# Layer 0 of a graph network: one bias matmul for four steps of the gate, and four scores taken together

### What does this kernel compute?

```python
feats = jnp.concatenate([edges, nodes[senders], nodes[receivers]], axis=-1)
h = jax.nn.relu(feats @ msg_w1 + msg_b1)          # 50000 x 256
h = h @ msg_w2 + msg_b2
msgs = h @ msg_w3 + msg_b3
g = jax.nn.relu(msgs @ ag_w1 + ag_b1)             # 50000 x 128
g = g @ ag_w2 + ag_b2
gate = (g @ ag_w3 + ag_b3)[:, 0]                  # one score for each edge
```

### What was edited?

The bias rows are kept four times side by side (3 x 512), so that one matmul lays the bias of four steps into a whole bank of PSUM; it is issued before the wait for the relu. The gate matmuls of two pairs then accumulate into that bank. The scores are taken once for two pairs, four instructions in a row, and `s_score` counts pairs of pairs. The load of the bias rows becomes 12 DMAs in place of 3.

```diff
             for n in range(3):
-                sp.dma_start(c.bg_parts[n:n + 1, :], c.bg_part[:, n, :]).then_inc(s_bias, 16)
-            sp.wait_ge(s_bias, 48)
+                for i in range(4):
+                    sp.dma_start(c.bg_parts[n:n + 1, i, :], c.bg_part[:, n, :]).then_inc(s_bias, 16)
+            sp.wait_ge(s_bias, 16 * 12)
...
-        gated = st.sb("gated", [P, 2, 2, D])
+        gated = st.sb("gated", [P, 2, 4, D])
...
             def gate_hidden(it, k):
                 q, s = it * PAIRS + k, k % 2
+                bank = p_gate[k // 2 % 2]
+                if s == 0:
+                    need(pe, s_score, it * (PAIRS // 2) + k // 2 - 1)
+                    nc.tensor.matmul(bank[:], c.ones_bf[0:3, :], c.bg_parts[:].rearrange("n a d -> n (a d)"),
+                                     start=True, stop=False, skip_group_check=True)
                 pe.wait_ge(s_hid_t, q + 1)
-                need(pe, s_score, q - 1)
                 for j in range(2):
-                    to = p_gate[s][:, j * P:(j + 1) * P]
-                    nc.tensor.matmul(to, c.ones_bf[0:3, :], c.bg_parts[:], start=True, stop=False)
+                    to = bank[:, (s * 2 + j) * P:(s * 2 + j + 1) * P]
                     for f in range(2):
                         last = nc.tensor.matmul(to, hid_t[:, s, f, j * P:(j + 1) * P], c.wg[:, f, :],
-                                                start=False, stop=(f == 1))
+                                                start=False, stop=(f == 1), skip_group_check=True)
                 last.then_inc(s_gmm, 1)
...
                 if messages:
+                    if s == 0:
+                        return
                     dve.wait_ge(s_gmm, q + 1)
-                    need(dve, s_score, q - 1)
-                    for j in range(2):
-                        ins = v.scalar_tensor_tensor(gated[:, s, j, :], p_gate[s][:, j * P:(j + 1) * P], 0.0,
+                    need(dve, s_score, it * (PAIRS // 2) + k // 2 - 1)
+                    for j in range(4):
+                        ins = v.scalar_tensor_tensor(gated[:, k // 2 % 2, j, :],
+                                                     p_gate[k // 2 % 2][:, j * P:(j + 1) * P], 0.0,
                                                      c.gate_w[:], ALU.max, ALU.mult,
-                                                     accum_out=c.score[:, bass.ds(q * 2 + j, 1)])
+                                                     accum_out=c.score[:, bass.ds(q * 2 - 2 + j, 1)])
                     ins.then_inc(s_score, 1)
...
-                dve.wait_ge(s_score, ITERS * PAIRS)
+                dve.wait_ge(s_score, ITERS * PAIRS // 2)
...
-            c.bg_parts = s9.sb("bg_parts", [3, D], BF16)
+            c.bg_parts = s9.sb("bg_parts", [3, 4, D], BF16)
```

### Where does the old version spend its time?

The page is one execution under the profiler, slowest core; times in us unless marked ns, Lnnn a source line. Parts: engine busy times, 40 slices in busy tenths (PEclk is TensorE's granted clock), DMA queues, the critical chain, the costliest instruction groups (busy, mean ns, idle before and its releaser), DMA issues. The chain is left out here.

```text
span 2479.1 us, 56422 instructions
## 1 busy us (share of the span) xinstructions
PE 1840.6 (74%) x11434; PEld 1468.9 (59%) x11435; DVE 1518.5 (61%) x4702; ACT 952.7 (38%) x2663; POOL 1279.9 (52%) x1385
## 2 busy tenths in 40 slices
PE   1208999999999959998666777766657677776773
PEld 1103888888888837777525666655542565665663
DVE  3715444444444469992356777777765667777775
ACT  0223333333333338882234444444423443444442
POOL 1322666656666500002037777777723777777771
PEclk9557999999999979999787655666758555556555
DMA  2233988889888838880045555555413444444441
GB/s 65 115 126 92 241 232 230 233 233 237 230 234 235 218 120 264 264 248 1 1 126 146 146 144 144 144 142 142 135 30 107 131 132 132 132 134 133 133 125 45
DMA packets 271845, 379.50 MB, mean 153 GB/s; under 512 B 101524, under 2 KB 171624, under 8 KB 270632
## 3 DMA queue, kind: packets, MB, share of 16 engines
q0 software_dynamic: 59904, 165.79, 26.2%
q1 hardware_dynamic: 179903, 146.56, 21.4%
q10 hardware_dynamic: 31929, 65.99, 7.1%
HBM read 287.34 MB, written 90.74 MB: 153 GB/s over the span
## 5 line engine op out<-in xcount | busy, mean ns | idle before, releaser
L1245 POOL DMA_INDIRECT edge_got<-gather_dram,edge_index x832 | 805.5, 968 | 290.7 <-issue 227.0
L1308 PE MATMUL edge_sum<-edge_got,edge_sum_hot 128*128 128x136 f32 (+1 forms) x1664 | 449.5, 419 | 241.5 <-DVE edge_got L1427 186.7
L1308 PEld LDWEIGHTS edge_sum<-edge_got,edge_sum_hot 128*128 128x128 f32 x1664 | 358.5, 297 | 285.9 <-issue 271.5
L1015 POOL DMA_INDIRECT score_got<-gather_dram,score_index x416 | 393.4, 946 | 249.6 <-issue 102.3
L1266 PE MATMUL edge_dst<-sums_table,edge_pick_hot 128*128 x2496 | 337.3, 291 | 76.2 <-DVE edge_prod L1369 55.2
L1120 DVE TENSOR_TENSOR score_got<-score_dst,score_got 128x512 f32<-128x512 f32 x208 | 143.9, 692 | 345.1 <-PE score_dst L1048 335.0
L1266 PEld LDWEIGHTS edge_dst<-sums_table,edge_pick_hot 128*128 128x128 bf16 x2496 | 274.6, 132 | 127.2 <-issue 95.1
L1071 PE MATMUL score_gate<-first_wg,score_hid_t 128*128 128x128 f32 x1664 | 297.1, 301 | 0.0
L1369 DVE TENSOR_TENSOR edge_prod<-edge_dst,edge_got 128x512 f32<-128x512 f32 x208 | 143.6, 690 | 241.9 <-DMA edge_got<-gather_dram,edge_index 208.8
L1339 ACT ACTIVATE edge_away<-keep_node_row,keep_neg_local 128x128 f32<-128x128 f32 x832 | 265.1, 390 | 0.0
L1093 ACT ACTIVATE score_hid_t<-score_hid 128x512 f32<-128x512 f32 x208 | 124.2, 597 | 341.6 <-PE score_hid L1059 333.5
(11 more groups left out here) (339 smaller groups left out, 2806.6 us busy)
## 6 DMA issues: line engine op xcount, KB each, us to landing
payload_dram<-score_got ACTq DMA_DIRECT2D x208, 257.0 KB
agg_pay<-payload_dram SPq DMA_DIRECT2D x208, 257.0 KB
edge_pick_hot<-hot_dram SPq DMA_DIRECT2D x208, 128.0 KB
score_local<-local_dram SPq DMA_DIRECT2D x104, 128.0 KB
hot_dram<-score_hot SPq DMA_DIRECT2D x104, 128.0 KB
edge_got<-gather_dram,edge_index POOLq DMA_INDIRECT x832
score_attr<-attr_dram SPq DMA_DIRECT2D x416, 24.0 KB
attr_dram<-stack_parts ACTq DMA_DIRECT2D x8, 1171.9 KB
```

What stands on the lines that cost most here:

```text
L1015: nc.gpsimd.indirect_dma_start(got[:, k, j, :], None, c.gather_dram[layer][:, :], bass.IndirectOffsetOnAxis(ap=index[:, k // 2, k % 2 * 2 ...
L1245: nc.gpsimd.indirect_dma_start(got[:, k, j, :], None, c.gather_dram[layer][:, :], bass.IndirectOffsetOnAxis(ap=index[:, k // 2 % 6, at:at ...
L1308: last = nc.tensor.matmul(p_sum[k % 4][:, j * F:(j + 1) * F], sum_hot[:, k // 2 % 4, at * P:(at + 1) * P], got[:, k, j, D:W], start=True, ...
```

### What were the times without the change?

| what | value |
|---|---|
| median of 3 runs | 2485.72 us (2483.47 to 2488.36) |
| the profiled execution | 2481.05 us, span 2479.1 us |
| the stretch of the layer-0 scores | from about 245 to about 876 us of the span |
| PE / DVE / ACT / POOL busy over the whole span | 74% / 61% / 38% / 52% |
| PE, from 250 to 800 us | no idle time ahead of its matmuls |
| DVE ahead of the sum L1120, from 250 to 800 us | idle 301.6 us over 182 instructions |
| score instruction L1134 with its read of the accumulator | 284 ns + 83 ns, for each step |
| gather L1015, from 250 to 800 us | 366 of them, 346.0 us busy, 204.4 us idle before them |

### Faster or slower?

Run time went down by 3.2%.

| | before | after |
|---|---|---|
| median | 2485.95 us (2483.47 to 2488.36, 4 runs) | 2404.64 us (2399.84 to 2409.78, 4 runs) |
| ratio | | 0.9684, 95% interval 0.9664 to 0.9705 |
| span of the profiled execution | 2479.1 us | 2404.3 us |
| gate products of layer 0, first start to last start | 245.2 to 876.4 us | 247.1 to 793.7 us |
| the same, a pair (208 pairs) | 3.03 us | 2.63 us |

The change made the kernel faster by 81.3 us, 3.2%. The stage of the layer-0 scores became shorter by 631.2 - 546.6 = 84.6 us; it began about 2 us later, a difference that lies within the spread of the profiles.

A forecast was written before the change was run, and what follows sets the result against it. The prediction took TensorE to bound the layer-0 scores and summed 2485.7 - 52 (bias matmuls) + 10 (DMA) + 4 (setup) to about 2448 us. It forecast 2447 us, 2428 to 2468 in 8 of 10 cases.

The forecast's parts named there:

- where the kernel is bound: Layer-0 scores: TensorE sets the pace at the full granted clock, about 3.03 us a pair, so its savings shorten the kernel.
- the price of a bias matmul: Layer-0 gate products: removing a pair's second bias matmul gives 0.25 us a pair, 52 us for 208 pairs.
- that the first bias matmul of a pair cancels: Layer-0 gate products: 0.16 us saved in odd pairs, 0.16 us more in even pairs for 384 more columns; net nothing.
- what the DMA engines take back: Layer-0 scores: DMA share rises from 0.86 to 0.94 and GpSimd already waits 57 us for stores; 10 us given back.
- Setup: Before the scores: 9 more bias DMAs in SyncE's queue ahead of weights and local rows; 4 us given back.
- VectorE: Layer-0 scores: a burst of four scores, about 1.5 us, fits idle time of some 1.6 us a pair; costs nothing.

### Why the prediction had the direction right and the size wrong

**The main cause.** Before, every pair of steps put two bias matmuls of 3 rows between matmuls of 96 and 128 rows, and TensorE, which bound the stage, lost time at each crossing from few rows to many and back: at such a place the next weights aren't loaded while the matmul before still runs. The change leaves one such place for two pairs instead of four. That is shown by a run that changed nothing of the kernel before but the rows of its bias matmuls, from 3 to 128 (zeros below the three): 2394.19 us against 2482.71 us, 88.5 us, where the whole change gained 81.3 us. With 64 rows the kernel stayed at 2481.12 us (beside 2485.25 us). With the change's grouping of scores but the narrow bias matmuls back at their places it took 2484.54 us (beside 2482.71 us), and with the four narrow ones standing in a row (which leaves out the bias of part of the steps) 2408.58 us, near the 2404.64 us of the one wide matmul.

**Right: where the kernel is bound.** The prediction said that TensorE sets the pace of the layer-0 scores, at the full granted clock, and that what a pair loses there shortens the kernel. The stage went from 631.2 to 546.6 us with TensorE busy for 149.95 of 150 us at the full granted clock, and the kernel from 2485.95 to 2404.64 us.

**Wrong: the price of a bias matmul, the step that failed.** The prediction took 0.25 us for the second one of a pair: 0.80 us from the start of one step's gate products (four records) to that of the next, less the 0.55 us that such a run of four takes with no bias matmul behind it. But the run of 0.55 us itself stood behind a bias matmul and was longer for it: in the changed kernel the eight records of a pair without a bias matmul take 0.95 us (503.77 to 504.72), so four take about 0.48 us. For the first one it took only the 0.16 us to its successor and forgot the wait ahead of it: the two transposes before it last 0.20 us with it behind them (501.78 to 501.98) and 0.10 us without (503.67 to 503.77). Measured over the whole stretch from the attributes' transposes to the hidden transposes, two bias matmuls cost 1.71 - 1.05 = 0.66 us, 0.33 us each, and the wide one costs 1.52 - 1.05 = 0.47 us. The sum should have been 0.66 - 0.47 / 2 = 0.425 us a pair, 88 us, in place of 0.25 us a pair, 52 us. The stage saved 0.41 us a pair. Of the 43 us between the gain that was forecast (38 us) and the one measured (81.3 us), 36 us (88 - 52) lie here and in the step told next.

**Wrong: that the first bias matmul of a pair cancels.** The prediction let it go in every second pair (-0.16 us) and made it four times as wide in the others (+0.16 us for 384 more columns), and so put it at nothing. By the numbers above it was 0.33 us gone in one pair and 0.14 us more in the other (0.47 - 0.33), a gain of 0.095 us a pair on average.

**Wrong in size: what the DMA engines take back.** The prediction gave back 10 us, since they would be busier in a shorter period and GpSimd would wait longer for stores. Their share did rise, from 0.86 to 0.99, a little over the 0.94 forecast, but TensorE had no idle time to speak of (149.95 of 150 us busy). A pair in the timeline took 2.605 us (500.83 to 506.04 is two pairs) and in the mean 2.63 us, so at most 0.025 x 208 = 5 us went that way. GpSimd's waits for stores fell from 57.0 to 24.8 us. But there was little room left below: without any bias matmul the stage took 2.55 us a pair and TensorE had idle time (145.49 of 150 us busy). GpSimd's two gathers alone need 2.53 us; whether they or the DMA engines (share 0.99) set that bound is open.

**Setup: not contradicted, and not shown.** 4 us were given back for nine more small DMAs. The stage began at 247.1 instead of 245.2 us. The profiles of the five kernels with twelve DMAs have it at 243.8 to 249.8 us, those of the three with three DMAs at 239.8 to 245.2 us: 5.6 us later in the mean. But the two ranges overlap and the kernels differ in more than these DMAs, so 4 us fit and no run isolates them. The whole time with the grouping and twelve DMAs, but narrow bias matmuls, didn't move (2484.54 against 2482.71 us).

**Right: VectorE.** Its four scores in a row were said to cost nothing. The kernel with the grouping but the narrow bias matmuls shows that at 3.03 us a pair (ratio 1.0013, 0.9998 to 1.0029). In the changed kernel, at 2.63 us, TensorE's 149.95 of 150 us busy leave no room for such a cost either. Nor is the grouping needed for the gain: the padding to 128 rows had it with the scores taken for each pair.

**What happens inside the array is open.** The Trainium skill, page "TensorEngine Tiling (Array Packing)", section "Key Properties", states that changing the tiling mode drains TensorE, and its section "Available Configurations" lists arrays of 128, 64 and 32 rows. The runs fit this and give the size: 3 and 64 rows amid 96 and 128 cost 0.24 us for a bias matmul, 128 rows none. That it is such a drain and no other loss at the same crossing is the reading that fits; the traces show only that no weights are loaded ahead there. The Trainium skill, page "TensorE: Matmul & The Clock Gate", section "LDWEIGHTS (loading the stationary operand)", says that the time of a weight load goes by its columns and not by its rows. The traces nearly agree, 91 ns with 3 rows, 92 ns with 64 and 99 ns with 128. So the load isn't longer with few rows; what changes is when it starts.

### What carries over to other kernels?

Price a matmul by the distance between fixed landmarks on both sides of it, and compare with a stretch that has none of its kind anywhere near, since part of its cost lies in its neighbours. In a stream like this one, of matmuls with 96 and 128 rows, try giving a bias of few rows zeros up to 128 rows, or gathering such matmuls in one place: here the padding took 88.5 us from a kernel of 2483 us with three small edits. When a bound is relaxed, look up the next one (here 2.55 us a pair, near the 2.53 us of GpSimd's two gathers) before trusting a larger saving.

### What did the runs show of the hardware that was not expected?

- A bf16 matmul of 3 or 64 rows and 128 columns, between matmuls of 96 and 128 rows, took 0.24 us more of TensorE's time in a pair's stretch than one of 128 rows (0.21 us over the whole stage); with 128 rows its successor started 0.06 us after it, though that one was f32. For the wide one of 512 columns the 3 rows cost 0.30 us (1.52 against 1.22 us).
- Around a bias matmul of 3 rows each weight load started together with its own matmul (502.78 and 502.94 us); with 128 rows the loads started 0.11 and 0.06 us ahead of theirs.
- The matmuls with 96 rows stood next to those with 128 at no such price: in the kernel before one of 96 rows and 256 columns started at 501.34 us and its successor of 128 rows at 501.45 us, 0.11 us later. Three matmuls of 128 rows and 256 columns in a row took 0.33 us there (501.45 to 501.78), 0.11 us each, so the step from 96 to 128 rows cost nothing.
- Four matmuls of 3 rows in a row, with a weight load each, took 504.04 - 503.71 = 0.33 us where the single one of 512 columns took 0.31 us.
- The DMA engines at a share of 0.99 and 269 GB/s still kept up with TensorE; before, the same work had them at 0.86 and 232 GB/s.
